# Eight-sublayer kernel: a reordered ternary stream, a reordered state-space stage with one convolution step on ScalarE, and an output norm moved into the next batch

## The chip, the cores and the metric

The kernel runs on one core of a Trainium2 chip. The metric is the time of one execution on the device in microseconds (us). The engines are TensorE (PE, its weight loads are PEld), VectorE (DVE), ScalarE (ACT), GpSimd (POOL) and SyncE (SP, which issues DMAs). Each has its own queue and works through it in order; they meet at semaphores only.

## The reference

Eight sublayers follow each other on x of shape (8, 512, 256), float32. Each is `x = x + layernorm(f(layernorm(x)))`. Three of the eight functions f are touched here:

- the ternary MLP (second sublayer): `h = gelu(x @ t(W1).T + b1)`, `out = h @ t(W2).T + b2` with 1024 hidden features, where t rounds a weight over its mean absolute value to -1, 0 or 1;
- the state-space sublayer (third): a projection gives x_inner, z, B, C and dt; x_inner goes through a causal convolution of four taps per channel and silu; with `dA = exp(A * dt)` and `dB = B * dt` the state `h = dA * h + dB * x` is scanned over 512 steps and `y = C . h + D * x`, gated with `silu(z)`, is projected out;
- angular attention (seventh): q and k are one number per head, `tanh(q) * pi/4`; `cos(k) * V` and `sin(k) * V` are summed cumulatively over time, weighted with `cos(q)` and `sin(q)`, divided by the like sum without V, and projected out.

The others (windowed attention, two token-mixing MLPs, distance attention, a spiking MLP) are as they were.

## The kernel before, in words

x stays in SBUF for the whole run. Each sublayer is a function that writes one block of code for each engine; `Fori` loops go over the 8 batches of 512 tokens. There is no planner: the order of the work on an engine is the order in which the functions write it, and semaphores with counted values tie the engines together. A batch is held as 4 tiles of 128 tokens, or transposed as 2 halves of 128 features with 512 tokens.

`NormIn` (a) and `NormOut` (z) are the two layernorms of a sublayer, split into steps that the sublayers place: `statistics` (VectorE: four BATCH_NORM_STATS2 at L107 or L180, the aggregates, adding epsilon), `gpsimd` or `invert` (GpSimd: a power of -0.5, L125 or L200), `normalise` (VectorE: four operations, L120 or L191) and `add` (GpSimd: adds the result to x, L207). `z.free` makes VectorE wait until the earlier batch's additions are done, since its rows are reused.

**Ternary MLP** (`gelu_mlp`, L743). Products are formed from a rounded part and its remainder (x_hi, x_lo; h_hi, h_lo). For each of 8 features f TensorE makes a first product (4 matmuls of 128x512, L929), ScalarE the gelu (L912) and the rounded copy (L915), VectorE the remainder (`rest_of_h`, L827), TensorE the second product (8 matmuls of 128x256, L938) into psO, which collects over f. TensorE runs three features ahead and finishes a batch's eight second products before the next batch; the next batch's x is turned (`a.tensor`, L132) after its first product number 6, rounded by ScalarE (L904) and its remainder formed by VectorE (`rest_of_x`, L822) at the end of VectorE's batch. `take_output` (L834) adds the bias and frees psO.

**State-space** (`state_space`, L1120). The scan inside 64-step chunks is done in six levels. At level L TensorE forms 128 small products (L1605) into psL, VectorE and GpSimd scale Ct and Bt (L1291, L1415), and VectorE copies the new entries under a mask into SD (`place`, L1302, 128x256 at a time, for each half k of the head pairs). Bank pair k of psL serves half k, so level L waits until level L - 1 is placed. Between the levels TensorE does other products: gates, weights, the turned xs (L1684), and the next batch's turned rows (L1554). `turn_inputs` (L1614) transposes Bt after the levels. `convolve` (L1272, L1276) runs four steps per channel tile on VectorE, the first a product, the others multiply-adds on xs in place; its input x_pad comes from ScalarE (L1498). `keep_busy` is a filler product whose result is not used.

**Angular attention** (`angular_attention`, L2421). For n = 0 to 7 VectorE forms kv (L2496), ScalarE rounds it (L2623), GpSimd forms the remainder (L2573), TensorE the running sums (L2700, L2697), VectorE weighs them (L2506) and GpSimd adds (L2579). The next batch's n = 0 and its denominators are done at the end of a batch; then stands the batch's output norm.

## Time and profile before

| | |
|---|---|
| median of 3 runs | 2411.12 us (2408.37 to 2411.16) |
| profiled execution, its own time | 2415.68 us |
| its span, mean granted TensorE clock | 2414.0 us, 0.954 |
| PE busy | 2175.8 us, 90% |
| VectorE busy | 1712.4 us, 71% |
| ScalarE busy | 1057.8 us, 44% |
| GpSimd busy | 963.8 us, 40% |
| ternary stage, first to last product | about 238 to 407 us |
| state-space stage | about 411 to 1091 us |
| angular attention | about 1717 to 2160 us |

The engines overlap, so busy shares don't add up. A wait of an engine counts for the time only where that engine is what the others wait for. A granted clock of 1.00 is TensorE's 2.4 GHz level, 0.50 its 1.2 GHz level. Times in the rows below are counted from the span's start.

### The profile page before, as it was taken

Reading aid. Unit: us, or ns where it says so; the run is one execution under the profiler, and the core shown is the slowest. Engines: PE = TensorE matmul, PEld = TensorE weight load, DVE = VectorE, ACT = ScalarE, POOL = GpSimd, SP = SyncE. Lnnn points to the kernel's source line nnn. Section 1 sums busy time; section 2 is a strip of 40 time slices with the busy share of each in tenths; the row PEclk is TensorE's granted clock in tenths of the full one; section 3 lists DMA queues with packets and bytes.
Section 4 is the critical chain, followed back from the end, with each engine's and each line's share of the span. In section 5 each row is a group of like instructions: output and inputs, shape, how many; then the busy total and the mean of one; then the engine's idle time right before and its main releaser. Section 6 shows DMA issues by size and latency. Waiting matters only on the chain. (4 is left out here: it accounts for less than half of the span.)

```text
span 2414.0 us, 55160 instructions
## 1 busy us (share of the span) xinstructions
PE 2175.8 (90%) x20916; PEld 1487.9 (62%) x20916; DVE 1712.4 (71%) x3765; ACT 1057.8 (44%) x1655; POOL 963.8 (40%) x849
## 2 busy tenths in 40 slices
PE   7998888899999999988889999979899999989995
PEld 5776777466656665666544544547566666666663
DVE  4666777667887788768868878779655555546887
ACT  3444554444333433325356666655233333333331
POOL 0211223545654564553412223234566555550111
PEclk9998898999999999989989999989999999999998
DMA  4001000000000000000000000010100000000000
GB/s 133 1 0 52 1 0 14 2 2 3 3 2 2 2 2 2 2 3 22 13 1 1 0 0 0 1 40 1 35 1 0 0 0 0 0 1 9 17 17 26
DMA packets 21603, 24.88 MB, mean 10 GB/s; under 512 B 3649, under 2 KB 20033, under 8 KB 21185
## 3 DMA queue, kind: packets, MB, share of 16 engines
q1 hardware_dynamic: 21440, 22.50, 2.9%
q8 instruction: 129, 2.11, 0.4%
q14 instruction: 34, 0.27, 0.0%
HBM read 18.30 MB, written 4.19 MB: 9 GB/s over the span
## 5 line engine op out<-in xcount | busy, mean ns | idle before, releaser
L2038 DVE TENSOR_SCALAR l_wts<-l_psS,l_k_norm 128x384 f32<-128x384 f32 (+3 forms) x512 | 242.9, 544 | 73.9 <-PE l_psS L2308 73.5
L200 POOL TENSOR_TENSOR out_rs<-out_ve,minus_half 128x4 f32<-128x4 f32 x64 | 70.7, 1104 | 476.8 <-DVE out_ve L185 476.7
L1544 PE MATMUL l_psT<-l_xnT,arena 128*128 128x512 f32 x512 | 233.7, 604 | 0.0
L2573 POOL TENSOR_TENSOR l_kv_lo<-l_kv,l_kv_hi 128x1024 fp32r<-128x1024 f32 x64 | 152.1, 2381 | 121.3 <-ACT l_kv_hi L2623 121.3
L125 POOL TENSOR_TENSOR in_rs<-in_ve,minus_half 128x4 f32<-128x4 f32 x64 | 73.6, 1150 | 263.9 <-DVE in_ve L112 263.8
L2197 ACT ACTIVATE l_wts<-l_wts,l_decay 128x1280 f32<-128x1280 f32 x128 | 166.3, 1360 | 6.8 <-DVE l_wts L2038 6.8
L1544 PEld LDWEIGHTS l_psT<-l_xnT,arena 128*128 128x128 f32 x512 | 95.1, 192 | 106.9 <-issue 93.6
L2104 POOL TENSOR_SCALAR_AFFINE_SELECT l_wts<-l_wts 128x512 f32<-128x512 f32 (+1 forms) x93 | 70.6, 789 | 186.7 <-ACT l_wts L2197 186.7
L207 POOL TENSOR_TENSOR x<-x,l_out_y 128x256 f32 (+1 forms) x172 | 129.3, 781 | 29.5 <-DVE l_out_y L191 29.5
L1605 PEld LDWEIGHTS l_psL<-l_Ct,l_Bt 64*64 64x64 f32 x6144 | 102.0, 136 | 55.6 <-issue 51.8
L2623 ACT CAST l_kv_hi<-l_kv 128x1024 fp32r<-128x1024 f32 x64 | 67.0, 1046 | 150.6 <-DVE l_kv L2496 149.9
L1605 PE MATMUL l_psL<-l_Ct,l_Bt 64*64 64x32 f32 x6144 | 109.4, 222 | 23.8 <-issue 10.0
L120 DVE TENSOR_SCALAR xn<-x,in_mv,in_rs 128x256 f32 (+1 forms) x224 | 100.3, 511 | 36.7 <-POOL in_rs L125 36.2
L1415 POOL TENSOR_TENSOR l_Bt<-l_Bt,l_tot 128x512 f32<-128x512 f32 x80 | 115.8, 1466 | 19.4 <-PE l_psL L1605 18.5
L2305 PE MATMUL l_psS<-l_q,l_kz 32*128 32x512 f32 (+3 forms) x1024 | 99.0, 478 | 22.7 <-DVE l_wts L2038 22.7
L1083 PE MATMUL l_psH<-l_xnT,arena 128*128 128x512 f32 x256 | 117.9, 592 | 1.2 <-ACT l_xnT L139 1.2
L1091 PE MATMUL l_psO<-arena,l_h 128*128 128x256 f32 x512 | 118.3, 379 | 0.0
L2719 PE MATMUL l_psC<-arena,l_headsT 128*128 128x256 f32 x512 | 116.2, 380 | 0.0
L1091 PEld LDWEIGHTS l_psO<-arena,l_h 128*128 128x128 f32 x512 | 96.5, 190 | 30.6 <-issue 19.8
L191 DVE TENSOR_SCALAR l_out_y<-o,out_mv,out_rs 128x256 f32<-128x256 f32 x172 | 88.9, 579 | 31.1 <-POOL out_rs L200 31.1
L2719 PEld LDWEIGHTS l_psC<-arena,l_headsT 128*128 128x128 f32 x512 | 94.9, 190 | 11.6
L180 DVE BATCH_NORM_STATS2 out_st<-o 128x6 f32<-128x256 f32 x256 | 89.5, 413 | 16.0 <-PEq L2429 13.0
(316 smaller groups left out, 5380.0 us busy)
## 6 DMA issues: line engine op xcount, KB each, us to landing
x<-x_dram SPq DMA_DIRECT2D x8, 512.0 KB, 7.2
arena<-l_W_dram SPq DMA_DIRECT2D x4, 1024.0 KB, 9.3
out_dram<-x SPq DMA_DIRECT2D x8, 512.0 KB, 2.9
arena<-l_W_in_dram SPq DMA_DIRECT2D x1, 2056.0 KB, 8.3
arena<-l_W_V_dram SPq DMA_DIRECT2D x1, 1024.0 KB, 5.8
arena<-l_W_O_dram SPq DMA_DIRECT2D x1, 1024.0 KB, 7.7
arena<-l_Wq_dram SPq DMA_DIRECT2D x2, 256.0 KB, 3.5
arena<-l_Wk_dram SPq DMA_DIRECT2D x2, 256.0 KB, 4.0
```

The lines of the kernel that those rows point to most:

```text
L120: ve.tensor_scalar(self.xn[:, t:t + 1, :], self.x_tile(n, t), self.mv[:, t, 0:1], self.rs[:, t:t + 1], ALU.subtract, ALU.mult).then_inc(se ...
L207: self.nc.gpsimd.tensor_tensor(xt, xt, self.y[:, t:t + 1, :], ALU.add).then_inc(self.added, 1)
L1083: mm = nc.tensor.matmul(psH[f % HB][:, :], W1[:, c, f * P:(f + 1) * P], xnT[:, c, 1:T + 1], start=c == 0, stop=c == EC - 1)
L1091: mm = nc.tensor.matmul(half_bank(t), h[:, f, t * P:(t + 1) * P], W2[:, f, :], start=f == 0 and t % 2 == 0, stop=f == FT - 1, skip_group_c ...
L1415: gp.tensor_tensor(b, b, t[:, :, :, 1:2].to_broadcast([P, 2, T // (2 * m), m]), ALU.mult).then_inc(b_ready, 1)
L1544: mm = te.matmul(ps[:, :], w["W_in"][:, c, cols:cols + P], xnT[:, c, 1:T + 1], start=c == 0, stop=c == EC - 1)
L1605: mm = te.matmul(psL[2 * k + b][hf * DS:(hf + 1) * DS, at:at + 32], Bt[r, p, t:t + DS], late, start=True, stop=True, skip_group_check=True)
L2038: ins = ve.tensor_scalar(wts[:, f, 4 * par + k, cols(t)], psS[n % RING][:, T_COL[t][0] - first:T_COL[t][0] - first + T_COL[t][1]], k_norm[ ...
L2197: sc.activation(v, v, ACT.Exp, scale=decay[:, h:h + 1]).then_inc(exp_ready, 1)
L2305: mm = te.matmul(ps, lhs[slot, f, t * P:(t + 1) * P], q[slot, f, 0:n], start=t == REGIONS[j][0], stop=False, skip_group_check=True)
L2573: nc.gpsimd.tensor_tensor(kv_lo[t % 3][:, half, :, :], kv[n % 2][:, :, :], kv_hi[t % 3][:, half, :, :].bitcast(F32), ALU.subtract).then_in ...
L2719: mm = nc.tensor.matmul(psC[t][:, 0:E], headsT[:, t % 2, k, :], W_O[:, k, :], start=k == 0, stop=k == 7)
```

## The change

- Ternary MLP. TensorE's batch is written out: the second products of features 6 and 7 of batch i - 1 stand between the first three first products of batch i; second product 0 stands after first product 3, and first products 4 to 7 are interleaved with second products 0 to 2; 3, 4 and 5 end the batch. VectorE begins a batch with the next batch's input statistics, takes the output after two remainders, and forms the remainder of x before the last remainder of h. Second product 0 waits for half of W2 only.
- State-space. TensorE's loop over batches is written out. `place` takes both halves at once (128x512), and three bank pairs take turns, so that a level waits for the placing three levels back. The output norm's `normalise` and the next input norm's `statistics` swap places on VectorE; on GpSimd the inverse stands after level 2, the additions after levels 4 and 5, `weight_skip` after all levels. A `keep_busy(1)` stands ahead of the next batch's turned rows. ScalarE writes x_pad and, with a scaled copy, the convolution's unshifted step into xs; VectorE has three steps left, all multiply-adds. ScalarE waits for the earlier batch's `skip` before that.
- Angular attention. The output norm's statistics stay at the end of a batch; its `normalise` stands in the next batch behind n = 2, its additions at the next batch's end on GpSimd, its inverse ahead of the next batch's n = 1.

```diff
@@ gelu_mlp, VectorE
             def body(i, before, more):
-
-                if before:
-                    take_output(i - 1)
+                if more:
+                    a.statistics(eng, i + 1)
                 rest_of_h(i, 0)
                 rest_of_h(i, 1)
-                if more:
-                    a.statistics(eng, i + 1)
+                if before:
+                    take_output(i - 1)
                 rest_of_h(i, 2)
...
-                for f in range(5, FT):
+                for f in range(5, FT - 1):
                     rest_of_h(i, f)
                 if more:
                     rest_of_x(i + 1)
+                rest_of_h(i, FT - 1)
@@ gelu_mlp, TensorE
-            def body(i, more):
+            def body(i, before, more):
                 eng.wait_ge(x_ready, i * EC + EC)
...
+                first_product(i, 0)
+                if before:
+                    second_product(i - 1, FT - 2)
+                first_product(i, 1)
+                if before:
+                    second_product(i - 1, FT - 1).then_inc(o_psum, 1)
+                first_product(i, 2)
+                first_product(i, 3)
+                eng.wait_ge(o_taken, i * 2 + 2)
+                eng.wait_ge(w_ready, 3)
+                second_product(i, 0)
+                eng.wait_ge(w_ready, 2)
+                first_product(i, 4)
+                second_product(i, 1)
+                first_product(i, 5)
+                if more:
+                    a.tensor(eng, i + 1)
+                second_product(i, 2)
+                first_product(i, 6)
+                eng.wait_ge(act_ready, i * FT + FT - HB)
+                first_product(i, 7)
+                eng.wait_ge(w_ready, 4)
+                for f in range(3, FT - 2):
+                    second_product(i, f)
@@ state_space
+        level_banks = [psL[0:2], psL[2:4], psY]
@@ state_space, VectorE
-                for k in range(TAPS):
+                for k in range(TAPS - 1):
                     for j in range(2 * half, 2 * half + 2):
                         if k == 0:
                             eng.wait_ge(moved, front(n, X) + j + 1)
-                            ve.tensor_scalar(xs[:, j, :], x_pad[:, j, 0:T], w["conv_w"][:, j * TAPS:j * TAPS + 1],
-                                             None, ALU.mult).then_inc(conv, 1)
...
-            def place(i, L, k):
+            def place(i, L):
                 m = 1 << L
...
+                wait_apart(g, eng, l_psum, i * 12 + 2 * L + 2)
+                if L:
+                    wait_apart(g, eng, placed, i * 12 + 2 * L)
                 for b in range(2):
+                    out = SD[:, b, :, :, :].rearrange("p a q (j e m) -> p (a q) j e m", e=2, m=m)
+                    data = level_banks[L % 3][b][:, :].rearrange("p (a j m) -> p a j m", a=16, m=m)
                     ve.copy_predicated(out[:, :, :, 1, :], mask, data).then_inc(placed, 1)
...
                     for k in range(2):
                         update(i, L, k)
-                        place(i, L - 1, k)
+                    place(i, L - 1)
                     if before and L == 1:
...
-                    if before and L == 2:
+                    if more and L == 2:
+                        a.statistics(eng, i + 1)
+                    if before and L == 3:
                         z.normalise(eng, i - 1, source)
-                    if more and L == 3:
-                        a.statistics(eng, i + 1)
@@ state_space, GpSimd
-                    if before and L == 1:
+                    if before and L == 2:
                         z.invert(eng, i - 1)
-                    if before and L == 3:
-                        z.add(eng, i - 1, 0, 2)
                     if more and L == 3:
                         a.gpsimd(eng, i + 1)
-                    if before and L == 4:
-                        z.add(eng, i - 1, 2, TT)
-                    if L >= 5:
-                        weight_skip(i, 2 * (L - 5))
-                        weight_skip(i, 2 * (L - 5) + 1)
+                    if before and L in (4, 5):
+                        z.add(eng, i - 1, 2 * (L - 4), 2 * (L - 3))
+                for p in range(NPAIR):
+                    weight_skip(i, p)
@@ state_space, ScalarE
+                if not (isinstance(n, int) and n == 0):
+                    eng.wait_ge(skip_ready, n * NPAIR)
                 for j in range(NPAIR):
-                    sc.copy(x_pad[:, j, TAPS - 1:], take(front(n, X + j), X + j)[:, :]).then_inc(moved, 1)
+                    ps = take(front(n, X + j), X + j)
+                    sc.copy(x_pad[:, j, TAPS - 1:], ps[:, :])
+                    sc.activation(xs[:, j, :], ps[:, :], ACT.Copy,
+                                  scale=w["conv_w"][:, j * TAPS + TAPS - 1:j * TAPS + TAPS]).then_inc(moved, 1)
@@ state_space, TensorE
-                    eng.wait_ge(placed, i * 24 + 4 * (L - 1) + 2 * k + 2)
+                if L >= 3:
+                    eng.wait_ge(placed, i * 12 + 2 * (L - 3) + 2)
...
                         if more:
+                            eng.wait_ge(placed, i * 12 + 6)
+                            keep_busy(1)
                             turn_rows(i + 1)
...
-            each_batch(eng, body)
+            for i in range(NB):
+                body(i, i < NB - 1)
@@ angular_attention, VectorE
+            def body(i, before, ahead, more):
                 for n in range(1, N):
                     key_values(i, n)
+                    if before and n == 2:
+                        z.normalise(eng, i - 1, source)
                     if n >= 3:
                         weigh(i, n - 3)
...
                 if more:
-                    z.vector(eng, i, lambda t: o[:, t, :], o_ready, TT)
+                    z.statistics(eng, i, source, o_ready, TT)
@@ angular_attention, GpSimd
                 if ahead:
                     a.gpsimd(eng, i + 2)
+                if before:
+                    z.add(eng, i - 1, 0, TT)
                 if more:
                     rest_of_rounded(i + 1, 0)
-                if more:
-                    z.gpsimd(eng, i)
+                    z.invert(eng, i)
```

## Rows read from the trace of the kernel before

**Rows 1.** Waits of TensorE, one ternary batch: us in total, times, longest.

```profile
PE l_psO L938 <- DVE l_h_lo L827: 3.0, 1, 3.0
```

**Rows 2.** Table by stretches: length; busy PE, PEld, DVE, ACT, POOL; clock, DMA, GB/s.

```profile
284.34:305.27 20.93, 17.91 (x107) 15.96 (x105) 15.71 (x38) 12.32 (x19) 6.15 (x6) 0.92 0.00 0
```

**Rows 3.** Waits of TensorE, six looped state-space batches.

```profile
PE l_psL L1605 <- issue: 7.9, 6, 1.5
PE l_psL L1605 <- POOL l_Bt L1415: 6.5, 6, 1.1
PE l_psT L1554 <- ACT l_xt L1512: 4.6, 6, 0.8
```

**Rows 4.** Table by stretches, the transposes of Bt in one batch.

```profile
652.90:656.10 3.20, 3.14 (x15) 3.15 (x16) 2.40 (x2) 1.46 (x3) 2.39 (x2) 0.50 0.00 0
```

**Rows 5.** Table by stretches, two angular batches.

```profile
1810.99:1866.88 55.89, 52.47 (x231) 37.78 (x229) 30.29 (x67) 18.46 (x28) 34.05 (x23) 0.94 0.00 0
1866.88:1920.95 54.07, 49.88 (x230) 36.62 (x229) 29.62 (x66) 18.46 (x28) 33.31 (x23) 1.00 0.00 0
```

**Rows 6.** Timeline of TensorE, ternary: start, duration, line, operation, count, idle before.

```profile
284.34 0.39 PE L929 MATMUL l_psH<-l_x_hi,l_tern 128*128 128x512 f32 x1
...
288.08 0.28 PE L938 MATMUL l_psO<-l_tern,l_h_hi 128*128 128x256 f32 x1
...
289.03 0.39 PE L929 MATMUL l_psH<-l_x_hi,l_tern 128*128 128x512 f32 x1
```

**Rows 7.** Timeline of TensorE, state-space, half of the turned xs.

```profile
644.21 1.09 PE L1684 MATMUL l_psT<-ident,l_xs 128*128 128x128 f32 x8
```

**Rows 8.** Timeline of VectorE, the ternary batch that starts at 305.27.

```profile
305.58 1.29 DVE L834 TENSOR_TENSOR o<-l_psO,arena 128x512 f32<-128x512 f32 x2 [1.89 <-PE l_psO L938]
307.77 0.69 DVE L827 TENSOR_TENSOR l_h_lo<-l_h_act,l_h_hi 128x512 fp32r<-128x512 f32 x1 [0.90 <-ACT l_h_hi L915]
...
313.04 1.38 DVE L120 TENSOR_SCALAR xn<-x,in_mv,in_rs 128x256 f32 x4 [0.91 <-POOL in_rs L125]
...
314.94 1.40 DVE L180 BATCH_NORM_STATS2 out_st<-o 128x6 f32<-128x256 f32 x4
...
318.35 2.20 DVE L191 TENSOR_SCALAR l_out_y<-o,out_mv,out_rs 128x256 f32<-128x256 f32 x4 [0.90 <-POOL out_rs L200]
320.47 2.94 DVE L827 TENSOR_TENSOR l_h_lo<-l_h_act,l_h_hi 128x512 fp32r<-128x512 f32 x3
323.34 1.28 DVE L822 TENSOR_TENSOR l_x_lo<-l_psT,l_x_hi 128x512 fp32r<-128x512 f32 x2
```

**Rows 9.** Timeline of VectorE, the seam between two angular batches.

```profile
1890.63 0.17 DVE L185 TENSOR_SCALAR out_ve<-out_mv 128x4 f32<-128x4 f32 x1
1891.92 2.22 DVE L191 TENSOR_SCALAR l_out_y<-o,out_mv,out_rs 128x256 f32<-128x256 f32 x4 [1.12 <-POOL out_rs L200]
1894.06 1.27 DVE L2496 TENSOR_TENSOR l_kv<-l_psT,l_trig 128x512 f32<-128x512 f32 x2
...
1898.93 1.29 DVE L2496 TENSOR_TENSOR l_kv<-l_psT,l_trig 128x512 f32<-128x512 f32 x2 [2.40 <-POOL l_kv_lo L2573]
```

**Rows 10.** Timeline of TensorE, the same seam: the values for n = 1.

```profile
1889.01 1.88 PE L2672 MATMUL l_psT<-arena,l_xnT 128*128 128x512 f32 x4
```

**Rows 11.** Timeline of VectorE, one state-space batch.

```profile
634.63 0.75 DVE L1302 COPY_PREDICATED l_SD<-arena,l_psL 128x256 f32<-128x256 uint32 x2
...
641.29 3.11 DVE L120 TENSOR_SCALAR xn<-x,in_mv,in_rs 128x256 f32 x4
...
681.11 4.06 DVE L1276 SCALAR_TENSOR_TENSOR l_xs<-l_x_pad,arena,l_xs 128x512 f32<-128x512 f32 x6
```

**Rows 12.** Timeline of GpSimd, the angular seam: the four additions.

```profile
1892.52 2.88 POOL L207 TENSOR_TENSOR x<-x,l_out_y 128x256 f32 x4 [0.64 <-DVE l_out_y L191]
```

**Rows 13.** Waits of TensorE, the last state-space batch's levels.

```profile
PE l_psL L1605 <- issue: 2.1, 2, 1.1
```

**Rows 14.** DMA queues over the six looped state-space batches: packets, MB, share.

```profile
q8 instruction: 71, 1.16, 1.1%
```

More of the change, by code:

```diff
@@ L966, in _ @@
             eng.wait_ge(w_ready, 1)
-            each_batch(eng, body)
+            body(0, False, True)
+            with eng.Fori(1, NB - 1) as i:
+                body(i, True, True)
+            body(NB - 1, True, False)
+            second_product(NB - 1, FT - 2)
+            second_product(NB - 1, FT - 1).then_inc(o_psum, 1)
 def spiking_mlp(nc, g, tag, w):
@@ L1354, in body @@
                     totals(i + 1)
-                    eng.wait_ge(xs_ready, i * NPAIR + NPAIR)
-                    eng.wait_ge(filled, own(i, XT) + TT)
-                    eng.wait_ge(skip_ready, i * NPAIR + NPAIR)
                     convolve(i + 1, 0)
@@ L1598, in level @@
                     for q in range(TT):
[L1599 removed]
+                        at = (p * TT + q) * 32
                         for b in range(2):
@@ L2530, in first_values, with source @@
                 denominators(n)
-            def body(i, ahead, more):
+            def source(t):
+                return o[:, t, :]
+            def body(i, before, ahead, more):
                 for n in range(1, N):
                     key_values(i, n)
+                    if before and n == 2:
+                        z.normalise(eng, i - 1, source)
                     if n >= 3:
@@ L2580, in add, with body @@
                                         wsum[:, n % 2, 1, :], ALU.add).then_inc(heads_ready, 1)
-            def body(i, ahead, more):
+            def body(i, before, ahead, more):
                 for n in range(1, N):
@@ L2601, in _ @@
             rest_of_rounded(0, 0)
-            with eng.Fori(0, NB - 2) as i:
-                body(i, True, True)
-            body(NB - 2, False, True)
-            body(NB - 1, False, False)
+            body(0, False, True, True)
+            with eng.Fori(1, NB - 2) as i:
+                body(i, True, True, True)
+            body(NB - 2, True, False, True)
+            body(NB - 1, True, False, False)
         @block.scalar
```

49 lines of the change are left out of this document (15 added, 34 removed).

## The prediction

> **What bounds the kernel now.** I read the page's engine shares first (the table above): TensorE is busy for 90% of the span and VectorE, the next, for 71%, so a change pays where TensorE stands still or runs at half clock. Then I read TensorE's waits and the table by stretches in the three stages that the diff touches.
>
> In the ternary stage each batch has one wait of 3.0 us, for VectorE's remainder `h_lo` [rows 1]: the second products of the last features are queued while VectorE is still in its norms. The granted clock over such a batch of 20.9 us is 0.92 [rows 2].
>
> In the state-space stage (six batches of the loop, 81.9 us each) TensorE's waits are short and have different causes: 7.9 us for nothing that the profile shows ("issue"), 6.5 us for GpSimd's update of `l_Bt`, 4.6 us for ScalarE's copies into `l_xt` [rows 3]. Just behind them the transposes of `l_Bt` run at clock 0.50 [rows 4].
>
> In angular attention a batch takes 54.1 us at clock 1.00 and 55.9 us at 0.94 [rows 5].
>
> **Ternary stream.** No matrix product is added or removed. TensorE now takes the last two second products of a batch between the first ones of the next, VectorE runs the input statistics first, and takes the output after two remainders. A first product takes 3.74/4 = 0.94 us, a second one 0.95 us [rows 6], the eight transposes about 1.0 us (a like group of eight takes 1.09 [rows 7]). TensorE alone would need 8 x 0.94 + 8 x 0.95 + 1.0 = 16.1 us a batch. What sets the new period is VectorE's chain; I follow it from the first product of a batch at 0, with durations of [rows 8]. Today the first remainder starts 307.77 - 305.27 = 2.5 us after that start. The second feature's product now comes 1.9 us later (one first and one second product between), so its remainder runs from 4.4 to 5.0. Then in VectorE's order: output taken (1.3) to 6.3, remainder (0.6 net of overlap) to 6.9, normalise and a remainder (314.94 - 313.04 = 1.9) to 8.8, output statistics until the output norm can start (318.35 - 314.94 = 3.4, which holds a remainder and GpSimd's power) to 12.2, output norm (2.1) to 14.3. The next two remainders lie beside GpSimd's additions, where three took 2.94 today, so 0.98 each: 16.3. The remainder of x (1.2) ends at 17.5, and the next batch's first product waits for it. Period 17.5 against 20.9: 3.4 us over six periods, 20.4. TensorE's idle time is then 1.4 us in two pieces, and I take full clock. The first batch gains some 0.6 us (the input statistics delay its first second product by 1.9 us, the two deferred products make that good); the last one loses about 1.2, as the next stage's norm and the output now queue behind the contended remainders. Sum -20; from -29 (TensorE's 16.1) to -8 (the other remainders contended too: five or six x 0.36, period 19.3 to 19.6).
>
> The Trainium skill ("SBUF — State Buffer", Who interferes with whom) says that a VectorE instruction with two SBUF inputs contends with a GpSimd instruction that reads SBUF, and that the later one fully blocks. The 0.98 against 0.69 us agrees with contention, not with blocking for a whole addition (0.7 us); by whole blocking each of the two remainders would cost 0.4 us more, and the stage would gain some 5 us less.
>
> **Angular attention.** VectorE's order at a batch's start was: output statistics, a wait of 1.12 us for GpSimd's power, output norm 2.22, first and second `l_kv`, idle 2.40, third `l_kv` [rows 9]. Now statistics only; the norm stands behind `l_kv` number two. The first `l_kv` needs its matrix product, which is over at 1889.01 + 1.88 = 1890.89 [rows 10], just when the statistics end (about 1890.8). So it starts at about 1891.0 and not 1894.06: 3.05 us earlier, and what follows (rounding, GpSimd's remainder, running sum) hangs on it. The norm then falls into the idle 2.40 before the third `l_kv`. It takes 2.22 where it stood; beside GpSimd a normalise of the same size took 3.11 in the state-space stage [rows 11] against 1.38 alone [rows 8]. GpSimd's remainder of `l_kv` now lies beside it. I bound its overflow by 0 and 3.05 (nothing gained) and take 3.11 - 2.40 = 0.7. GpSimd's four additions (2.88 us [rows 12]) move to the end of the next batch, behind the power for the input norm, where GpSimd has nothing to do until the following batch's first `l_kv` is rounded: nothing, and 2.9 us a batch if that cover were gone. Seven batches x 2.35 = 16.5. Two of the seven run at 0.94 clock and take 1.8 us more; with TensorE's idle time at the start nearly halved I count both back, 3.6. Sum -20, from -25 to 0.
>
> **State-space.** *Issue wait.* TensorE's program is written out for eight batches in place of a loop. A wait of 1.3 us stands in the middle of the first level of each loop turn after the first: 7.9 in six. But the last batch, already straight code, shows two such waits, 2.1 us [rows 13]. Today's total is 10.0. Straight code could cost 0 to 8 x 2.1 = 16.8; the loop's first turn shows none, and I take 5: -5. The Trainium skill ("Runtime: NRT & Kernel Launch", Instruction fetch mechanics) says that a taken branch breaks sequential prefetch while straight code is fetched ahead, mostly hidden; by that alone the sum would be 5 us lower, and the last batch's 2.1 us speaks against it.
>
> *GpSimd.* The first two additions stood before the update for level 4; they go behind it. The 6.5 us in six batches and a smaller wait in the first go: -7 (0 if VectorE's half of that update is as late). VectorE's work before level 4 keeps its sum, only the norms' order changes.
>
> *Filler.* One `keep_busy` (a plain product of 512 columns, half of the 1.88 us of [rows 10]) before the turned rows fills the wait for ScalarE, 4.6 in six, 0.77 each: +1.
>
> *Clock.* Fifteen transposes take 3.14 us at 0.50 [rows 4], eight take 1.09 at full clock [rows 7], so some 1.0 us is lost in each of seven batches. With the waits ahead smaller and filled I count 5 of 7: -5, from 0 to -7.
>
> *Wide copies.* Two masked copies of 512 columns replace four of 256. Two narrow ones take 0.75 [rows 11]. The trace has no wide one: two cost between 0.75 (as two narrow ones) and 1.5. I take 1.3, nearer to double, since twice as much is moved. VectorE's total hardly changes, but the last pair now ends some 0.5 us later and the transposes of `l_Bt` wait for it: +3, from 0 to +6.
>
> *Convolution.* VectorE loses one of four steps (the six others of a half: 4.06 us alone [rows 11]); ScalarE gains four scaled copies a batch, beside copies for which it waits on TensorE. Both lie under TensorE's products and are counted at nothing; bounded by -2 (VectorE was late) and +3 (ScalarE's four are). ScalarE's new wait for `skip`, now weighted after the levels, stands some 20 us after that work; queued behind it are the copies of X and C, for which TensorE and GpSimd wait.
>
> Sum -5 - 7 + 1 - 5 + 3 = -13, from -30 to +10. No DMA is moved, nor anything on SP's queue.
>
> **Total.** -20 - 20 - 13 = -53. The profiled execution took 2415.7 us (span 2414.0), which gives 2362.7; it lies 4.6 above the median 2411.1, so for timed runs I say **2358**.
>
> **Rivals.** (1) TensorE becomes the bound: the port contention is milder than I priced and the clock stays up. Ternary -29, angular -25, state-space -24: 2333. For it: VectorE's contention comes in only some rows; against: the ternary chain leaves 1.4 us open. (2) VectorE and GpSimd become the bound: ternary -8, angular -10, state-space -3: 2390. For it: VectorE runs back to back through the first five levels; against: most of its operands there were ready ahead of TensorE. (3) Slower, by one mechanism: the written-out program is fetched too late. The six loop batches fetch 71 packets of program [rows 14], about 12 a batch; over their 491 us each takes 1.1% x 16 x 491 / 71 = 1.2 us. If TensorE waited for every one of 96, that is 115 us, less the 5 that I have counted: 2468. It decides from 53/96 = 0.6 us a packet on; the straight-line last batch lost 2.1 us, at a dozen packets 0.2 each, which speaks against it. (4) The change doesn't do what it says: the half clock stays everywhere. Then 5 + 3.6 less is gained: 2367, a part of my own range.
>
> **Chances.** My forecast with (4) 0.58, (1) 0.20, (2) 0.15, (3) 0.05, the rest 0.02. The range 2330 to 2392 leaves out (3) and the ends of (1) and (2). A measurement of this kernel tells 0.2% (4.8 us) from no change. Faster than that 0.92, within it 0.03, slower 0.05.
>
> **What will show it.** Ternary: the 3.0 us wait for `h_lo` gone, a period of 17.5 us, the remainder of x as releaser of the next first product. Angular: the first `l_kv` straight after the statistics, the third one about 0.7 us behind its old distance, periods near 51.5. State-space: no wait in the first level, none for `l_Bt` in level 4, 80 us or less a batch, full clock at the transposes of `l_Bt`. I am wrong if a ternary period is over 19 us, if the third `l_kv` is 3 us late, or if waits for "issue" grow.

## The result, and the profile after

The changed kernel takes 2398.4 us, median of 5 runs (2395.2 to 2401.2), against 2411.1 us, median of 5 (2407.5 to 2412.1). The ratio is 0.9944 (95% interval 0.9929 to 0.9959): 0.56% faster, where 2.2% was forecast and the range ended at 2392. The direction was right, the size a quarter of the forecast.

The profiled execution has a span of 2399.5 us against 2414.0. Its page, engine shares first:

```profile
PE 2165.7 (90%) x20930; PEld 1478.6 (62%) x20930; DVE 1741.1 (73%) x3637; ACT 1078.4 (45%) x1687; POOL 946.5 (39%) x849
```

VectorE does less (no fourth convolution step) and yet is busy 28.7 us longer than the 1712.4 of before. That is the first sign: its instructions have become longer. By stage, from the first product of one stage to that of the next, the two traces differ by -18.4 us in the ternary stage, -2.2 in the state-space stage, +5.3 in angular attention and +0.8 in all other stages together.

**Ternary.** Waits of TensorE over the whole stage, then one batch in the table by stretches (length; busy PE, PEld, DVE, ACT, POOL; clock):

```profile
PE l_psH L928 <- DVE l_x_lo L821: 6.6, 6, 1.1
PE l_psO L937 <- DVE l_h_lo L826: 4.9, 1, 4.9
```

```profile
297.15:315.35 18.20, 16.47 (x105) 14.47 (x105) 15.68 (x39) 12.53 (x19) 5.81 (x6) 1.00 0.00 0
```

The wait of 3.0 us in each batch for `l_h_lo` [rows 1] is left only once, in the first batch. The releaser of the next batch's first product is the remainder of x, six times. A batch takes 18.2 us at clock 1.00 where it took 20.9 at 0.92 [rows 2].

**Angular attention.** VectorE at the seam of two batches, as [rows 9]:

```profile
1814.72 0.17 DVE L185 TENSOR_SCALAR out_ve<-out_mv 128x4 f32<-128x4 f32 x1
1815.28 1.29 DVE L2515 TENSOR_TENSOR l_kv<-l_psT,l_trig 128x512 f32<-128x512 f32 x2 [0.40 <-PE l_psT L2698]
...
1818.03 5.23 DVE L191 TENSOR_SCALAR l_out_y<-o,out_mv,out_rs 128x256 f32<-128x256 f32 x4
1823.18 1.27 DVE L2515 TENSOR_TENSOR l_kv<-l_psT,l_trig 128x512 f32<-128x512 f32 x2
```

The first `l_kv` starts 0.56 us behind the statistics, as forecast. But the norm takes 5.23 us in place of 2.22, and the third `l_kv` starts 7.90 us behind the first one, where it was 4.87. The 3.0 us gained are lost again inside the same idle time. Looked at one operation at a time, VectorE and GpSimd (narrow stretches of the two timelines):

```profile
1818.03 2.20 DVE L191 TENSOR_SCALAR l_out_y<-o,out_mv,out_rs 128x256 f32<-128x256 f32 x1
1820.15 2.46 DVE L191 TENSOR_SCALAR l_out_y<-o,out_mv,out_rs 128x256 f32<-128x256 f32 x1
1822.53 0.72 DVE L191 TENSOR_SCALAR l_out_y<-o,out_mv,out_rs 128x256 f32<-128x256 f32 x2
```

```profile
1817.73 2.35 POOL L2597 TENSOR_TENSOR l_kv_lo<-l_kv,l_kv_hi 128x1024 fp32r<-128x1024 f32 x1 [1.75 <-ACT l_kv_hi L2649]
1820.03 2.43 POOL L2597 TENSOR_TENSOR l_kv_lo<-l_kv,l_kv_hi 128x1024 fp32r<-128x1024 f32 x1
```

The two go in step: one norm operation lasts until GpSimd's remainder is over (1820.23 against 1820.08, 1822.61 against 1822.46), and when GpSimd is done two norm operations take 0.72 together. TensorE pays for it twice: it waits 2.75 us for `l_wsum`, then runs at half clock (timeline of TensorE; table by stretches, the half-clock piece and one whole batch):

```profile
1825.80 0.63 PE L2723 MATMUL l_psC<-l_kv_hi,l_rest 128*128 128x512 f32 x1 [2.75 <-DVE l_wsum L2525]
```

```profile
1825.80:1829.50 3.70, 3.70 (x9) 2.91 (x10) 2.24 (x4) 1.04 (x1) 3.70 (x3) 0.54 0.00 0
1846.47:1903.29 56.82, 52.49 (x231) 38.31 (x229) 34.50 (x66) 18.47 (x28) 33.79 (x23) 0.94 0.00 0
```

Three of the batches of before had such a stretch, now six have one, and most batches take 55.3 to 56.8 us where it was 54.1 or 55.9 [rows 5].

**State-space.** Waits of TensorE over six batches, as [rows 3]:

```profile
PE l_psL L1621 <- DVE l_Ct L1305: 14.3, 12, 2.0
PE l_psL L1630 <- DVE l_SD L1318: 5.3, 6, 0.9
...
PE l_psT L1603 <- issue: 2.2, 6, 0.4
PE l_psT L1700 <- issue: 1.5, 1, 1.5
```

The waits that I had counted down are gone: no issue wait in the first level, none for GpSimd's `l_Bt` before level 4, none for `l_xt` ahead of the turned rows. A new one has their place, 14.3 us for VectorE's `l_Ct`; the larger part of it (2.0 a batch) stands before level 4, and behind it runs a half-clock stretch, the second of the batch, that was not there before. The transposes of Bt wait 0.9 for the wide copies, 0.5 more than before, as counted, and still run at half clock; a batch takes 81.0 to 83.8 us, not the 80 or less of the forecast. Table by stretches, then VectorE and GpSimd before level 4, one norm operation at a time:

```profile
621.00:624.40 3.40, 3.40 (x50) 2.99 (x43) 3.40 (x5) 1.17 (x2) 3.40 (x4) 0.51 0.02 5
```

```profile
615.12 1.03 DVE L191 TENSOR_SCALAR o<-o,out_mv,out_rs 128x256 f32<-128x256 f32 x1
616.08 1.18 DVE L191 TENSOR_SCALAR o<-o,out_mv,out_rs 128x256 f32<-128x256 f32 x1
617.18 0.81 DVE L191 TENSOR_SCALAR o<-o,out_mv,out_rs 128x256 f32<-128x256 f32 x1
```

```profile
614.91 1.10 POOL L1428 TENSOR_TENSOR l_Bt<-l_Bt,l_tot 128x512 f32<-128x512 f32 x1 [0.66 <-PE l_psL L1621]
615.96 1.14 POOL L1428 TENSOR_TENSOR l_Bt<-l_Bt,l_tot 128x512 f32<-128x512 f32 x1
617.07 0.77 POOL L207 TENSOR_TENSOR x<-x,o 128x256 f32 x1
```

The same step as in angular attention: 3.60 us for the four in all. In the trace of before the output norm took 1.35, since it started as GpSimd's pair of updates ended (VectorE, then GpSimd, before):

```profile
632.76 1.35 DVE L191 TENSOR_SCALAR o<-o,out_mv,out_rs 128x256 f32<-128x256 f32 x4
```

```profile
629.91 2.99 POOL L1415 TENSOR_TENSOR l_Bt<-l_Bt,l_tot 128x512 f32<-128x512 f32 x2
```

### The profile page after: what moved, and what is told of

It reads as the page before. It is cut to its first block and busy times, and to the rows that moved or that the text cites. A ratio compares the mean times of both kernels' runs of the same rounds, so it can differ in the third digit from the quotient of the medians.

```text
span 2399.5 us, 54490 instructions
## 1 busy us (share of the span) xinstructions
PE 2165.7 (90%) x20930; PEld 1478.6 (62%) x20930; DVE 1741.1 (73%) x3637; ACT 1078.4 (45%) x1687; POOL 946.5 (39%) x849
## 5 line engine op out<-in xcount | busy, mean ns | idle before, releaser
L120 DVE TENSOR_SCALAR xn<-x,in_mv,in_rs 128x256 f32 (+1 forms) x224 | 111.0, 557 | 32.4 <-POOL in_rs L125 31.8
L1428 POOL TENSOR_TENSOR l_Bt<-l_Bt,l_tot 128x512 f32<-128x512 f32 x80 | 100.6, 1276 | 83.5 <-PE l_psL L1621 42.1
L191 DVE TENSOR_SCALAR l_out_y<-o,out_mv,out_rs 128x256 f32<-128x256 f32 x172 | 109.0, 695 | 23.3 <-POOL out_rs L200 23.3
L1290 DVE SCALAR_TENSOR_TENSOR l_xs<-l_x_pad,arena,l_xs 128x512 f32<-128x512 f32 x96 | 106.0, 1171 | 0.1
L1084 ACT ACTIVATE l_h_relu<-l_psH 128x512 f32<-128x512 f32 x64 | 38.3, 598 | 137.3 <-PE l_psH L1098 137.3
```

The source lines that it names most:

```text
L120: ve.tensor_scalar(self.xn[:, t:t + 1, :], self.x_tile(n, t), self.mv[:, t, 0:1], self.rs[:, t:t + 1], ALU.subtract, ALU.mult).then_inc(se ...
L191: ve.tensor_scalar(self.y[:, t, :], source(t), self.mv[:, t, 0:1], self.rs[:, t:t + 1], ALU.subtract, ALU.mult).then_inc(self.normed, 1)
L1290: ve.scalar_tensor_tensor(xs[:, j, :], x_pad[:, j, k:k + T], w["conv_w"][:, j * TAPS + k:j * TAPS + k + 1], xs[:, j, :], ALU.mult, ALU.add ...
L1428: gp.tensor_tensor(b, b, t[:, :, :, 1:2].to_broadcast([P, 2, T // (2 * m), m]), ALU.mult).then_inc(b_ready, 1)
```

## The experiments

Fifteen kernels ran. Each ratio is to runs of the kernel before on the same chip, so differences are best read between ratios (0.001 is 2.4 us). A stage read from two single profiles is no finer: the first stage, whose code is the same in every kernel, ends up to 4.9 us sooner and 3.2 us later than in the profile of before. The theories: **A**, VectorE's norm operations stand still beside GpSimd's, so a norm moved to a place where GpSimd works costs what GpSimd's operations last; **E** and **G**, the ternary edit moves TensorE's state-space loop to another place of the program and makes the wait at the loop's top longer; the rivals are named with each.

| kernel | median us | ratio (95%) |
|---|---|---|
| changed kernel | 2398.4 | 0.9944 (0.9929 to 0.9959) |
| 1 angular as before | 2393.1 | 0.9921 (0.9897 to 0.9945) |
| 2 ternary alone | 2418.4 | 1.0036 (1.0021 to 1.0051) |
| 3 angular norm quiet | 2368.9 | 0.9838 (0.9815 to 0.9860) |
| 4 remainders cut | 2367.9, one run | |
| 5 state-space norm quiet | 2376.3 | 0.9850 (0.9830 to 0.9870) |
| 6 TensorE loop back | 2423.1 | 1.0052 (1.0036 to 1.0069) |
| 7 no filler | 2394.6 | 0.9922 (0.9901 to 0.9943) |
| 8 ternary, batches written out | 2406.3 | 0.9981 (0.9970 to 0.9993) |
| 9 both norms quiet | 2349.7 | 0.9751 (0.9734 to 0.9769) |
| 10 state-space norm order back | 2404.4 | 0.9980 (0.9961 to 1.0000) |
| 11 four matmuls ahead | 2398.7, one run | |
| 12 64 matmuls ahead | 2434.4 | 1.0094 (1.0074 to 1.0115) |
| 13 as 9, narrow copies and more back | 2361.8 | 0.9785 (0.9766 to 0.9804) |
| 14 as 9, convolution on VectorE | 2351.5 | 0.9748 (0.9729 to 0.9768) |
| 15 as 9, no filler | 2356.4 | 0.9760 (0.9740 to 0.9781) |

### Angular attention

**1. Angular attention as it was,** the rest changed (the function's diff taken back whole, in the main):

```diff
-                    if before and n == 2:
-                        z.normalise(eng, i - 1, source)
...
-                    z.statistics(eng, i, source, o_ready, TT)
+                    z.vector(eng, i, lambda t: o[:, t, :], o_ready, TT)
```

> The changed kernel with angular attention as it was before (the norm's two halves together at the end of the batch). Theory A (the output norm inside the next batch runs beside GpSimd's two remainders, is stretched from 2.22 to 5.23 us, and so uses up what the earlier key-value product gave): angular attention alone cost some 4.5 us between its first and last queries-and-keys products in the two profiles, so this kernel takes 2393 us (2390 to 2396), under the changed kernel's 2398.4. Rival B (the angular part gave something, or nothing, and what is missing was lost elsewhere): 2398 us or more.

Ratio 0.9921 against 0.9944: 5.5 us less, with intervals that overlap, so the times alone don't rule out rival B's nothing. From the first to the last queries-and-keys product the profiles give 366.5 us for it and 372.9 for the changed kernel. The angular part costs some 5 us; that the norm's place is the cause is shown by runs 3 and 4.

**3. The norm at a quiet place.**

```diff
                     key_values(i, n)
-                    if before and n == 2:
-                        z.normalise(eng, i - 1, source)
...
                 if ahead:
-                    a.vector(eng, i + 2)
+                    a.statistics(eng, i + 2)
+                if before:
+                    z.normalise(eng, i - 1, source)
+                if ahead:
+                    a.normalise(eng, i + 2)
@@ ScalarE, output(i, 0)
+                    eng.wait_ge(z.normed, i * TT)
```

> The changed kernel with the output norm of the batch before moved from behind the third key-value product to the place between the statistics and the norm of the next input, where VectorE and GpSimd both idle in the profile of the changed kernel (1849 us); ScalarE's first output copy then waits for it. Theory A: the four norm operations take 1.2 to 1.4 us in place of 5.23, the third key-value product comes 4.9 us behind the first one and not 7.9, the half-clock window in the middle of the batch is gone; 3 to 4.5 us of each of six batches, so 2376 us (2369 to 2382). Rival B (the loss comes from the earlier statistics or from the moved additions, or another engine sets the batch): 2393 to 2400 us.

2368.9 us, 29.5 under the changed kernel (25.5 by the ratios, 28.3 in the stage between the two profiles), at the lower edge of the range that I had given. VectorE at the norm's new place and at the seam, then one batch in the table by stretches:

```profile
1838.55 1.38 DVE L191 TENSOR_SCALAR l_out_y<-o,out_mv,out_rs 128x256 f32<-128x256 f32 x4
```

```profile
1808.75 1.29 DVE L2515 TENSOR_TENSOR l_kv<-l_psT,l_trig 128x512 f32<-128x512 f32 x2 [0.40 <-PE l_psT L2705]
...
1813.78 1.29 DVE L2515 TENSOR_TENSOR l_kv<-l_psT,l_trig 128x512 f32<-128x512 f32 x2 [2.20 <-POOL l_kv_lo L2599]
```

```profile
1835.83:1887.21 51.38, 49.75 (x231) 36.70 (x229) 30.76 (x66) 18.47 (x28) 33.84 (x23) 1.00 0.00 0
```

The norm takes 1.38, the third `l_kv` starts 5.03 us behind the first one, and behind the first batch none has a half-clock stretch: 51.0 to 51.4 us each, the period that I had forecast (near 51.5). Theory A holds.

**4. GpSimd's neighbours taken away, the norm left.** For n = 1 and 2 the remainder is one column of 256, so it is left out of these two chunks.

```diff
+                cols = slice(0, 1) if n in (1, 2) and not (isinstance(i, int) and i == 0) else slice(0, HALF)
-                nc.gpsimd.tensor_tensor(kv_lo[t % 3][:, half, :, :], kv[n % 2][:, :, :],
+                nc.gpsimd.tensor_tensor(kv_lo[t % 3][:, half, :, cols], kv[n % 2][:, :, cols],
```

> The changed kernel, its norm where it is, but GpSimd's two remainders beside it (the second and third of each batch but the first) cut to one column of 256, so that the remainder is left out of these two chunks. Theory A: the four norm operations take 1.2 to 1.4 us in all, the third key-value product comes 4 us behind the first one or sooner, and the batch falls by 3 to 5 us. Rival C (the norm is long by itself at this place, for its source or its target): still 4 us or more.

```profile
1815.39 1.38 DVE L191 TENSOR_SCALAR l_out_y<-o,out_mv,out_rs 128x256 f32<-128x256 f32 x4
```

Same place, source and target, and 1.38 us. The norm is not long by itself; what it stands beside makes it long. Batches take 50.5 us, 5 less on the mean; a part of that can be the left-out work itself.

### State-space

**2. The ternary stage alone:** the kernel before with the diff's part in `gelu_mlp`, and nothing of the two other parts.

> The kernel before with the ternary stage alone changed. Both theories: the ternary batches come down from 20.9 to 18.1 us, so 2411 - 19 = 2392 us (2390 to 2394). Together with the kernel whose angular part is undone it gives the state-space part: by the traces of the two kernels that is -2 us (-4 to 0); by a rival by which the state-space part did most of what was forecast and the angular part lost more, -8 us or below.

A miss for both theories: 2418.4 us, slower than before. The ternary batches are down to 18.2 us as they should be, but the untouched state-space stage has grown by 18.0 us in this profile, its six looped batches by 20.6 (511.7 against 491.1), with batches of 83 and 87 us in turn. TensorE at the top of a batch, before and in this kernel (timelines):

```profile
619.74 1.83 PE L1605 MATMUL l_psL<-l_Ct,l_Bt 64*64 64x32 f32 x111
622.87 0.47 PE L1605 MATMUL l_psL<-l_Ct,l_Bt 64*64 64x32 f32 x17 [1.31 <-issue]
```

```profile
605.97 0.30 PE L1620 MATMUL l_psL<-l_Ct,l_Bt 64*64 64x32 f32 x5
608.77 2.75 PE L1620 MATMUL l_psL<-l_Ct,l_Bt 64*64 64x32 f32 x123 [2.49 <-issue]
```

The wait that came after 111 matmuls comes after 5, and is 2.5 us and not 1.3; after it every second batch runs its first level at half clock:

```profile
521.50:527.50 6.00, 6.00 (x126) 4.62 (x126) 3.99 (x5) 1.74 (x3) 3.21 (x2) 0.50 0.02 4
```

**11 and 12. The loop moved in the program.** The kernel with the ternary edit, with 4 or 64 unused matmuls ahead of the loop:

```diff
+            for _ in range(4):
+                te.matmul(psY[0][:, 0:32], w["W_in"][:, 0, 0:P], w["W_in"][:, 0, 0:32], start=True, stop=True)
             each_batch(eng, body)
```

> The kernel before with the ternary stage changed, and four matmuls of 32 columns, whose result nothing uses, ahead of TensorE's state-space loop. Theory G (how many matmuls run before the wait at the loop's top depends on where the loop stands in TensorE's program: 111 in the kernel before, 5 with the ternary edit): the wait comes after 1 matmul in place of 5, 2.3 to 2.9 us. Rival F (the stage's start in time decides): still after 5, since the start moves by well under 1 us.

> The same with 64 such matmuls. Theory G: the wait stands after a count that is neither 5 nor 1; if that count is large (60 or more) the wait is 1.4 to 2.0 us and the time 2390 to 2410 us, if it is small, 2412 to 2422 us. Rival F: after 5, and 2412 to 2422 us.

```profile
605.49 2.05 PE L1620 MATMUL l_psL<-l_Ct,l_Bt 64*64 64x32 f32 x124 [0.24 <-issue]
608.17 0.30 PE L1620 MATMUL l_psL<-l_Ct,l_Bt 64*64 64x32 f32 x4 [0.62 <-issue]
```

With four matmuls the wait comes after 124, in all six batches; the issue waits fall from 15.5 us to 7.4 over the looped batches, these to 81.3 to 83.0 us, and the kernel to 2398.7. The stage starts only 0.6 us later, counted from the first ternary product, so rival F falls, and the place in the program decides. (In run 6 the first level starts 1.2 us sooner than in run 2, counted in the same way, and the wait still comes after 5.) The counts I had wrong both times: after 1 expected, and with 64 matmuls neither 5 nor 1. It comes after 5 again:

```profile
433.43 24.12 PE L1748 MATMUL l_psY<-arena 128*128 128x32 f32 x128
...
627.78 0.30 PE L1620 MATMUL l_psL<-l_Ct,l_Bt 64*64 64x32 f32 x5
630.29 1.99 PE L1620 MATMUL l_psL<-l_Ct,l_Bt 64*64 64x32 f32 x102 [2.21 <-issue]
```

The 64 take 24.1 us, most of it at half clock and 5.6 of it in a wait for `l_Ct` that run 2 has there anyway; the kernel takes 16 us more than run 2, and its issue waits are those of run 2.

**6 and 8. The loop alone.** In 6 TensorE's batches are in a loop again, all else as changed; in 8 they are written out beside the ternary edit, with norms, copies and convolution as before (the same two lines, the other way round).

```diff
-            for i in range(NB):
-                body(i, i < NB - 1)
+            each_batch(eng, body)
```

> The changed kernel with TensorE's state-space batches in a loop again, all else as changed. Theory E (the ternary edit puts the loop at another place of TensorE's program; in the kernel with that edit alone the issue wait at the loop's top is 2.3 to 2.9 us and not 1.4, and the half clock follows it in every second batch; writing the batches out takes this away): issue waits of 1.4 to 2.9 us come back before the first level, and the time is 2412 us (2404 to 2420). Rival F (the longer batches of that kernel come from when the stage starts, not from its program): 2396 to 2402 us.

> The kernel before with the ternary stage changed, and of the state-space part only that TensorE's batches are written out; norms, copies and convolution as before. Theory E: the issue wait of 2.3 to 2.9 us before the first level is gone, with the half clock behind it, and the time is 2390 us (2382 to 2396), 28 us under the kernel with the ternary edit alone. Rival F (the start of the stage decides): 2410 us or more. If theory A holds beside E, this kernel also beats the one with all of the state-space part.

Run 6: 2423.1 us, 25 over the changed kernel and 3 over the range of theory E; the wait is back after 5 matmuls (waits of six batches):

```profile
PE l_psL L1621 <- issue: 14.2, 6, 2.8
```

Run 8 gains 13 of the 28 us that theory E gave it, and so hits neither theory's range. (Its profiled execution took 2414.6 us, 8 above its median.) The issue wait at the top is gone, but with it went what kept VectorE and GpSimd apart. In the trace of before, the output norm behind level 2 started at 632.76, as GpSimd's pair of updates ended (632.90, rows above). Now the levels come sooner, GpSimd's next update follows at once, and the norm lies beside it (waits of TensorE over six batches, VectorE, GpSimd):

```profile
PE l_psL L1620 <- DVE l_SD L1317: 12.4, 7, 2.1
```

```profile
618.96 3.57 DVE L191 TENSOR_SCALAR o<-o,out_mv,out_rs 128x256 f32<-128x256 f32 x4
```

```profile
617.34 3.01 POOL L1430 TENSOR_TENSOR l_Bt<-l_Bt,l_tot 128x512 f32<-128x512 f32 x2
620.50 1.15 POOL L1430 TENSOR_TENSOR l_Bt<-l_Bt,l_tot 128x512 f32<-128x512 f32 x1 [0.15 <-PE l_psL L1620]
```

**10. The old order of the norms** in the changed kernel (output norm behind level 2, input statistics behind level 3, GpSimd's steps where they were).

```diff
-                    if more and L == 2:
-                        a.statistics(eng, i + 1)
-                    if before and L == 3:
+                    if before and L == 2:
                         z.normalise(eng, i - 1, source)
+                    if more and L == 3:
+                        a.statistics(eng, i + 1)
@@ GpSimd: z.invert at L == 1, z.add of two tiles at L == 3 and L == 4
```

> The changed kernel with the state-space norms and GpSimd's part of them in the order of before (output norm behind the second level, input statistics behind the third), the rest as changed. Theory A1 (the new order of the norms brought the output norm beside GpSimd's update): the norm falls back to 1.35 us and the time to 2385 us (2380 to 2392). Theory A2 (the loop's wait at the top of the batch had kept the two apart, and without it they meet at either place, as in the kernel with only the ternary edit and the written-out batches, 3.57 us): the norm stays at 3.4 us or more and the time at 2399 us (2394 to 2405).

2404.4 us, the norm at 3.4 us: theory A2. Both places are beside GpSimd once the loop's wait is gone (VectorE; waits of TensorE over six batches):

```profile
611.65 3.42 DVE L191 TENSOR_SCALAR o<-o,out_mv,out_rs 128x256 f32<-128x256 f32 x4
```

```profile
PE l_psL L1623 <- POOL l_Bt L1428: 15.1, 6, 2.5
```

The new order is the better one, by 6 us between the medians and 9 between the ratios: in the old one TensorE waits 2.5 us a batch before level 4 for GpSimd's update, which stands behind the power of the input norm, which in turn waits for VectorE's input statistics behind level 3.

**5. The norm at a quiet place.**

```diff
                     if more and L == 2:
                         a.statistics(eng, i + 1)
-                    if before and L == 3:
-                        z.normalise(eng, i - 1, source)
...
                 if more:
                     step_sizes(i + 1)
+                if before:
+                    z.normalise(eng, i - 1, source)
@@ GpSimd
-                    if before and L in (4, 5):
-                        z.add(eng, i - 1, 2 * (L - 4), 2 * (L - 3))
                 for p in range(NPAIR):
                     weight_skip(i, p)
+                if before:
+                    z.add(eng, i - 1, 0, TT)
```

> The changed kernel with the state-space output norm moved from behind the third level to behind the step sizes, where VectorE waits 3.8 us and GpSimd idles 13 us in the profile of the changed kernel; GpSimd's additions then follow its skip weights. Theory A (the norm at its new place runs beside GpSimd's update, is stretched from 1.35 to 3.60 us, and makes TensorE wait 1.96 us before the fourth level): the norm takes 1.2 to 1.5 us, the wait before the fourth level falls under 0.8 us, 1.5 to 3 us for each of six or seven batches, so 2384 us (2377 to 2391). Rival D (the unrolled TensorE program, the wide copies or the half clock set the batch, and the norm's place does not): 2395 to 2401 us.

```profile
PE l_psL L1621 <- DVE l_Ct L1305: 2.8, 6, 0.5
```

```profile
638.58 2.21 DVE L191 TENSOR_SCALAR o<-o,out_mv,out_rs 128x256 f32<-128x256 f32 x4
```

2376.3 us, 22 less than the changed kernel, a little more than the range said. The wait for `l_Ct` falls from 14.3 to 2.8. The norm takes 2.21 and not 1.2 to 1.5: its own additions, which GpSimd starts behind the first operation, stretch it (as they did in angular attention before, 2.22 [rows 9]); there it waits for nobody. Of 23 us between the two profiles 19.5 lie in this stage; the rest is the net of the other stages, whose code is the same.

**7. Without the filler** ahead of the turned rows in the changed kernel.

```diff
-                            eng.wait_ge(placed, i * 12 + 6)
-                            keep_busy(1)
                             turn_rows(i + 1)
```

> The changed kernel without the one filler matmul and its wait ahead of the turned rows. By the prediction's sum the filler costs 1 us in all, and it fills a wait for the rows that was there before: 2397 us (2393 to 2401) under theory A. A rival, by which the filler keeps TensorE's clock up at this place: a third half-clock stretch in the batches and 2402 us or more.

2394.6 us; the interval overlaps that of the changed kernel, and run 15 goes the other way. What the filler is worth can't be told from nothing here.

### Together

**9. Both norms at their quiet places.**

> The changed kernel with both output norms at quiet places: the angular one between statistics and norm of the next input, the state-space one behind the step sizes. Theory A: the two gains measured alone add up, -29.5 and -22 us on 2398.4, so 2347 us (2340 to 2354). A rival, by which either gain was partly one of where the half clock falls: 2355 to 2370 us.

2349.7 us, 0.9751 of the kernel before (0.9734 to 0.9769); with run 14, which can't be told from it, the fastest kernel of the case. The gains add up. One state-space batch; the angular batches are as in run 3:

```profile
593.52:675.05 81.53, 78.42 (x1305) 51.87 (x1305) 63.88 (x100) 34.80 (x57) 44.21 (x34) 0.96 0.01 2
```

**13 to 15. What the other state-space edits are worth,** each taken back from run 9: all of them (narrow copies, two pairs of banks, the convolution's step on VectorE, no filler, input statistics behind level 3, GpSimd's inverse and skip weights at their old levels), the convolution's step alone, the filler alone (as in 7). Of the convolution:

```diff
+                    ve.tensor_scalar(xs[:, j, :], x_pad[:, j, TAPS - 1:], w["conv_w"][...],
+                                     None, ALU.mult).then_inc(conv, 1)
...
-                    sc.activation(xs[:, j, :], ps[:, :], ACT.Copy,
```

> The kernel with both quiet norms (2349.7 us) with the rest of the state-space part taken back: placement copies per half, the levels' two old banks, the convolution's unshifted step on VectorE, no filler, input statistics behind the third level; TensorE's batches stay written out and the output norm stays behind the step sizes. Theory A with E (what the state-space part is worth lies in the written-out batches and in where the norm stands, the rest is worth nothing): 2350 us (2344 to 2356). Rival H (the wide copies pay, because a level no longer waits for the placement of the level before; with narrow copies that wait was 12.4 us in seven batches): 2360 us or more.

> The kernel with both quiet norms, the convolution's unshifted step on VectorE again, the rest of the state-space part as changed. By the prediction's sum (convolution 0): 2350 us (2345 to 2355). A rival, by which the freed VectorE time lets the next batch's first update come earlier (the second half of the convolution runs right up to it): 2356 us or more.

> The kernel with both quiet norms without the filler matmul ahead of the turned rows. By the run without it on the changed kernel (2394.6 against 2398.4): 2346 us (2341 to 2351). By the prediction's sum 1 us: 2349 us. A rival, by which the filler keeps the clock up: over 2353 us.

The ratios are 0.9785, 0.9748 and 0.9760 against 0.9751. The convolution's step is worth nothing, as in the sum, and the filler nothing that these runs can tell. All together are worth 8 us, with intervals that just overlap: 2361.8 us is in rival H's range and not in the other theory's. So what is left, the wide copies and their banks above all, rather gains some us than costs the 3 that I counted. Rival H names a reason, that a level no longer waits for the placement of the one before; in run 13, though, no wait for `l_SD` stands among TensorE's longest, its levels wait for GpSimd's `l_Bt`:

```profile
PE l_psL L1618 <- POOL l_Bt L1430: 5.3, 11, 1.0
```

So what each edit gives was not separated, and the mechanism stays open.

## Why the prediction was wrong

**Ternary: right in its own stage.** -18.4 us against -20. The wait for `h_lo` went, the remainder of x took its place, the clock came up. The period is 18.2 and not 17.5. Counted from the batch's first product, the output norm ends at 14.6 where my chain said 14.3; the two remainders behind it, priced at 0.98 each, then take 2.3 in place of 2.0 (VectorE, the batch that starts at 296.95):

```profile
311.51 2.37 DVE L826 TENSOR_TENSOR l_h_lo<-l_h_act,l_h_hi 128x512 fp32r<-128x512 f32 x2
```

The 0.98 was a mean of unlike operations: the three of [rows 8] took 1.21, 1.21 and 0.68, and only the first two lay beside an addition.

**Angular: the step that failed is "I ... take 3.11 - 2.40 = 0.7" for the norm's overflow.** The first `l_kv` did start 3 us earlier. But the overflow was 3.03 (the third `l_kv` at 7.90 behind the first and not 4.87), the outer bound of that term, where nothing is gained; and the idle time behind it brought the half clock to more batches instead of taking it from two. -20 became +5. Run 3 shows that the norm's place is what cost it, run 4 that the remainders beside it make it long. The price was a sum taken from a row with other neighbours. The four operations of that 3.11 took 0.53, 1.19, 0.81 and 0.82 us, and each ends 0.15 behind one of GpSimd's: two updates, then two additions of 0.77 (GpSimd, before):

```profile
640.30 2.47 POOL L1415 TENSOR_TENSOR l_Bt<-l_Bt,l_tot 128x512 f32<-128x512 f32 x2
642.74 1.50 POOL L207 TENSOR_TENSOR x<-x,o 128x256 f32 x2
```

In angular attention the neighbours are remainders of 2.35 to 2.43 us each. One norm operation lasts until the GpSimd operation beside it is over, so two of them cost some 4.7, and that could be worked out ahead of time from GpSimd's remainders in the trace of before, 2.38 on the mean.

The Trainium skill ("SBUF — State Buffer", Who interferes with whom) says that copies and `tensor_scalar` operations in a two-port mode take the pair of ports that VectorE shares with GpSimd for a whole instruction, and that the one that comes later blocks fully. I had weighed only its sentence on two SBUF inputs. The trace agrees with full blocking here: 2.20 and 2.46 us for operations that take 0.35 each when GpSimd rests; that they run in such a mode no run shows by itself. The 0.98 that I had set against blocking was misread as well: in that row an addition, a remainder, an addition and a remainder end at 321.13, 321.68, 322.26 and 322.81, about as if each ran only when the one before it was over.

**State-space: the step that failed is "VectorE's work before level 4 keeps its sum, only the norms' order changes".** The norm grew from 1.35 to 3.60 us beside GpSimd's update and additions, so VectorE's half of level 4's update was late in place of GpSimd's half: the -7 became the bound that I gave it (0). The new order is still worth something: with the old one that wait is GpSimd's again, 15.1 us in six batches (run 10). The clock's -5 did not come either. The transposes of Bt still run at half clock (631.3 to 634.7, granted clock 0.50) behind their wait of 0.9 for the wide copies, and the new wait adds a stretch of its own. In run 5 that second stretch is gone and the one at the transposes stays (from 628.2 on, in the batch that starts at 598.4). Moving the norm away brings 22 us (run 5). The range of this part was also added up wrongly: the bounds of its terms give -25 to +17, not -30 to +10.

**What I had not counted at all** is that the edits are not independent. The sum priced the ternary part by its own stage and the written-out program by the wait of 1.3 us in the trace of before. With the ternary edit the same loop waits 2.5 us, and the half clock follows: the two profiles say +18.0 us in the stage, which eats up what the ternary stage gained. Runs 1 and 2 put the state-space part at -27.7 us between ratios 1.0036 and 0.9921, their profiles at -18.9 in the stage. So the state-space part did gain, but on a base that the ternary part had made worse; seen from before and after the two look like -18 and -2. Writing the batches out was worth 13 us (run 8) to 26 (run 6) between ratios, where I had -5.

**Smaller terms.** Wide copies: two take 1.30 alone, as estimated (2.47 beside GpSimd, at 685.07), but run 13 speaks for a gain and not for a cost. Convolution 0: right. Filler +1: not to be told. The rival (3), a program fetched too late, did not come: the state-space batches show 3.7 us of issue waits in six, against 8.4 before. Rival (2), VectorE and GpSimd as the bound at 2390, is the nearest to what came, with a mechanism that I had priced too low.

## What to carry to other kernels

Before a VectorE norm is moved into an idle time, look at what GpSimd does in just that time, and price each of the norm's operations at the length of the GpSimd operation beside it, not at a stretched row from elsewhere. A wait that is taken away may have kept two engines apart: follow what now comes together. And a code edit in one stage can move a later loop in TensorE's program, so try the parts of a change one by one.

## What the runs showed that I had not expected

- Four unused matmuls ahead of a loop were worth some 16 us between the spans of two profiles (2412.3 and 2396.7). The wait at the loop's top came after 111, 5, 124 and 5 matmul records in the four kernels whose loop stands at different places, and is 1.3, 2.5, 0.6 and 2.2 us in the rows shown. The Trainium skill ("Runtime: NRT & Kernel Launch", Instruction fetch mechanics) says that a taken branch breaks the sequential prefetch; the written-out batches, which show no such wait at their top, agree.
- The same wait also did some good: with the old order of the norms it kept one at 1.35 us that takes 3.57 without it (run 8).
- A norm's own additions stretch it: 2.21 us when GpSimd adds each tile at once, 1.38 when it does so later.
